# The negated row maximum written straight into one f16 column of the queries, under other score scales

## The edit

The scales of the first layer's scores go from 512 x 256 to 4 x 8, those of the second from 64 x 1024 to 1 x 16, and the columns of ones beside the keys are 1.0 in place of 4096. The row-maximum instruction writes the negated maximum as f16 directly into one extra column of the queries; the two instructions that split it into a high and a low column go, with their tile and two semaphores. The second turning waits for the row maxima. Besides, the tanh of the gates moves from the start of ScalarE's program to its step 2, and the three small scalings made from it on VectorE to step 5.

```diff
-X_SCALE, W_SCALE, M_SCALE, C_SCALE, H_SCALE = 512.0, 256.0, 4096.0, 256.0, 256.0
-Q1_SCALE, K1_SCALE, V1_SCALE = 64.0, 1024.0, 1024.0
+X_SCALE, W_SCALE, C_SCALE, H_SCALE = 512.0, 256.0, 256.0, 256.0
+
+
+
+Q0_SCALE, K0_SCALE = 4.0, 8.0
+Q1_SCALE, K1_SCALE, V1_SCALE = 1.0, 16.0, 1024.0
...
-    extras0 = extras0[:, :, :, EXTRA0:EXTRA0 + 6].rearrange("p s (g j) (r k) -> p s g j r k", j=2, r=2)
+    extras0 = extras0[:, :, :, EXTRA0:EXTRA0 + 2 * EXTRAS].rearrange("p s (g j) (r k) -> p s g j r k", j=2, r=2)
...
-    negm = sb("negm", [P, 2, 2, 2], F32)
...
-    r_done, max_ok, mhi_ok, m_ok = sem("r_done"), sem("max_ok"), sem("mhi_ok"), sem("m_ok")
+    r_done, max_ok = sem("r_done"), sem("max_ok")
...
-            pool.memset(extras0[:, 0, :, :, :, 2], LIFT0)
-            pool.memset(extras0[:, 1, :, :, :, 2], LIFT0).then_inc(q0_const, 1)
+            pool.memset(extras0[:, 0, :, :, :, 1], LIFT0)
+            pool.memset(extras0[:, 1, :, :, :, 1], LIFT0).then_inc(q0_const, 1)
...
-            act.activation(cx[:, 0], ctx[:, :, :], ACT.Copy, scale=W_SCALE).then_inc(cx_hi, 1)
-            act.wait_ge(gates_in, 32)
-            act.activation(tanh_g[:, :], g_raw[:, :], ACT.Tanh).then_inc(gates_ok, 1)
+            act.activation(cx[:, 0], ctx[:, :, :], ACT.Copy, scale=K0_SCALE).then_inc(cx_hi, 1)
             act.wait_ge(q0_const, 1)
             q0_high(0)
             for k in range(4):
...
                 if i == 2:
                     q0_high(1)
+                    act.wait_ge(gates_in, 32)
+                    act.activation(tanh_g[:, :], g_raw[:, :], ACT.Tanh).then_inc(gates_ok, 1)
...
             def row_max(n):
-                width = S if n < UNITS0 else P * (1 + (n - UNITS0) // G1)
+
+                st, g = divmod(n, KV0) if n < UNITS0 else divmod(n - UNITS0, G1)
+                width = S if n < UNITS0 else P * (1 + st)
                 for r in range(2):
+                    to = (extras0[:, st, g, :, r, 0] if n < UNITS0 else
+                          q1[:, st, G1 * g + 2 * r:G1 * g + 2 * r + 2, 3 * D1])
                     dve.wait_ge(r_done, 2 * n + r + 1)
-                    dve.tensor_reduce(negm[:, n % 2, r], pR[r][:, :, 0:width], AX.X, ALU.max,
-                                      negate=True).then_inc(max_ok, 1)
-
-            def put_max(n):
-
-                dve.wait_ge(max_ok, 2 * n + 2)
-                if n < UNITS0:
-                    st, g = divmod(n, KV0)
-                    hi, lo = (extras0[:, st, g, :, :, k].rearrange("p j r -> p r j") for k in range(2))
-                    src = negm[:, n % 2]
-                else:
-                    st, g = divmod(n - UNITS0, G1)
-                    hi, lo = (q1[:, st, G1 * g:G1 * g + G1, 3 * D1 + k] for k in range(2))
-                    src = negm[:, n % 2].rearrange("p r j -> p (r j)")
-                dve.tensor_scalar(hi, src, 1.0 / M_SCALE, None, ALU.mult).then_inc(mhi_ok, 1)
-                dve.wait_ge(mhi_ok, n + 1)
-                dve.scalar_tensor_tensor(lo, src, 1.0 / M_SCALE, hi, ALU.mult, ALU.subtract).then_inc(m_ok, 1)
+                    dve.tensor_reduce(to, pR[r][:, :, 0:width], AX.X, ALU.max, negate=True).then_inc(max_ok, 1)
...
-            dve.wait_ge(gates_ok, 1)
-            for k, (column, scale) in enumerate(((2, C_SCALE * W_SCALE), (1, V1_SCALE * W_SCALE), (3, H_SCALE * W_SCALE))):
-                dve.tensor_scalar(gscale[:, k:k + 1], tanh_g[:, column:column + 1], 1.0 / scale, None,
-                                  ALU.mult).then_inc(gscale_ok, 1)
             dve.memset(bias[:, :], 0.0).then_inc(bias_ok, 1)
             q1_out(0)
             q1_out(1)
             row_max(0)
-            put_max(0)
             q1_out(2)
             row_max(1)
-            put_max(1)
             normalise(1)
             for i in range(STEPS0):
                 if i + 2 < UNITS0:
                     row_max(i + 2)
-                    put_max(i + 2)
                 if i + 3 < UNITS0:
...
+                    dve.wait_ge(gates_ok, 1)
+                    for k, (column, scale) in enumerate(((2, C_SCALE * W_SCALE), (1, V1_SCALE * W_SCALE),
+                                                         (3, H_SCALE * W_SCALE))):
+                        dve.tensor_scalar(gscale[:, k:k + 1], tanh_g[:, column:column + 1], 1.0 / scale, None,
+                                          ALU.mult).then_inc(gscale_ok, 1)
                     dve.wait_ge(bias_hi_ok, 1)
...
-                    pe.wait_ge(m_ok, n + 1)
+                    pe.wait_ge(max_ok, 2 * n + 2)
```

More of the change, by code:

```diff
@@ L48 @@
 EXTRA0 = R0 + 3 * D0
+EXTRAS = 2
 V0 = D0 + 1
@@ L411, in clear_q1 @@
                 pool.wait_ge(q1_zero, st + 1)
-                pool.memset(q1[:, st, :, 3 * D1 + 2:3 * D1 + 3], LIFT1).then_inc(q1_const, 1)
+                pool.memset(q1[:, st, :, 3 * D1 + 1:3 * D1 + 2], LIFT1).then_inc(q1_const, 1)
             pool.memset(wscale[:, :], W_SCALE).then_inc(wscale_ok, 1)
@@ L438, in _ @@
                     pool.wait_ge(kst1_zero, 1)
-                    pool.memset(kst1[:, :, :, 3 * D1:3 * D1 + 3], M_SCALE).then_inc(kst1_const, 1)
+                    pool.memset(kst1[:, :, :, 3 * D1:3 * D1 + EXTRAS], 1.0).then_inc(kst1_const, 1)
                     pool.memset(vst1[:, :, :, 0, D1:], 1.0)
@@ L493, in q0_high @@
                 src = xn[:, st, :].rearrange("p (h d) -> p h d", d=D0)
-                act.activation(q0[:, st, :, 0:D0], src, ACT.Copy, scale=X_SCALE).then_inc(qhi_ok, 1)
+                act.activation(q0[:, st, :, 0:D0], src, ACT.Copy, scale=Q0_SCALE).then_inc(qhi_ok, 1)
             def keys_out(name, dst):
@@ L522, in exps @@
                     act.wait_ge(o_done, UNIT_OF[u - P_SLOTS] + 1)
-                scale = (D0 ** -0.5 / (X_SCALE * W_SCALE) if n < UNITS0 else D1 ** -0.5 / (Q1_SCALE * K1_SCALE))
+                scale = (D0 ** -0.5 / (Q0_SCALE * K0_SCALE) if n < UNITS0 else D1 ** -0.5 / (Q1_SCALE * K1_SCALE))
                 act.activation(p_hi[:, u % P_SLOTS], pK[u % 2][:, :], ACT.Exp, scale=scale)
@@ L641, in _ @@
                             act.wait_ge(kst1_const, 1)
-                            product_high((kind, c), kst1[:, c, :, 0:D1], K1_SCALE / W_SCALE ** 2, kst1_hi)
+                            product_high((kind, c), kst1[:, c, :, 0:D1], K1_SCALE / (W_SCALE * K0_SCALE), kst1_hi)
                         else:
                             act.wait_ge(vst1_const, 1)
-                            product_high((kind, c), vst1[:, c, :, 0, 0:D1], V1_SCALE / W_SCALE ** 2, vst1_hi)
+                            product_high((kind, c), vst1[:, c, :, 0, 0:D1], V1_SCALE / (W_SCALE * K0_SCALE), vst1_hi)
                 if i == 5:
@@ L789, in q0_low @@
                 dve.scalar_tensor_tensor(q0[:, st, :, D0:2 * D0], xn[:, st, :].rearrange("p (h d) -> p h d", d=D0),
-                                         X_SCALE, hi, ALU.mult, ALU.subtract)
+                                         Q0_SCALE, hi, ALU.mult, ALU.subtract)
                 dve.tensor_copy(q0[:, st, :, 2 * D0:3 * D0], hi).then_inc(qlo_ok, 1)
@@ L842, in divide0 @@
                 dve.wait_ge(gates_ok, 1)
-                dve.tensor_scalar(rec[:, :], rec[:, :], tanh_g[:, 0:1], 1.0 / W_SCALE, ALU.mult, ALU.mult).then_inc(rec_ok, 1)
+                dve.tensor_scalar(rec[:, :], rec[:, :], tanh_g[:, 0:1], 1.0 / K0_SCALE, ALU.mult, ALU.mult).then_inc(rec_ok, 1)
                 dve.wait_ge(rec_ok, st + 1)
@@ L992, in _ @@
             for r in range(2):
-                ins = dve.memset(kst0[:, :, :, r, EXTRA0 + 3 * r:EXTRA0 + 3 * r + 3], M_SCALE)
+                at = EXTRA0 + EXTRAS * r
+                ins = dve.memset(kst0[:, :, :, r, at:at + EXTRAS], 1.0)
             ins.then_inc(kst0_const, 1)
             dve.wait_ge(cx_hi, 1)
-            dve.scalar_tensor_tensor(cx[:, 1], ctx[:, :, :], W_SCALE, cx[:, 0], ALU.mult, ALU.subtract).then_inc(cx_lo, 1)
+            dve.scalar_tensor_tensor(cx[:, 1], ctx[:, :, :], K0_SCALE, cx[:, 0], ALU.mult, ALU.subtract).then_inc(cx_lo, 1)
             dve.wait_ge(cx_lo, 1)
@@ L1032, in _ @@
                         hi = kst1[:, c, :, 0:D1]
-                        product_low(("k", c), kst1[:, c, :, 2 * D1:3 * D1], hi, K1_SCALE / W_SCALE ** 2, c + 1, kst1_hi)
+                        product_low(("k", c), kst1[:, c, :, 2 * D1:3 * D1], hi, K1_SCALE / (W_SCALE * K0_SCALE), c + 1, kst1_hi)
                         dve.tensor_copy(kst1[:, c, :, D1:2 * D1], hi).then_inc(kst1_dup, 1)
@@ L1036, in _ @@
                     for c in range(ST):
-                        product_low(("v", c), vst1[:, c, :, 1, 0:D1], vst1[:, c, :, 0, 0:D1], V1_SCALE / W_SCALE ** 2,
+                        product_low(("v", c), vst1[:, c, :, 1, 0:D1], vst1[:, c, :, 0, 0:D1],
+                                    V1_SCALE / (W_SCALE * K0_SCALE),
                                     c + 1, vst1_hi)
@@ L1103, in _ @@
                     row_max(UNITS0 + s - 1)
-                    put_max(UNITS0 + s - 1)
                 if 0 <= s - WEIGH1 < G1:
@@ L1143, in _ @@
```

(1 more changed line is left out.)

## What the kernel has to compute

```python
x = x + tanh(g_xattn[0]) * L0_xattn(layernorm(x), ctx, ctx)      # 32 heads, 8 kv heads, D = 16
x = x + tanh(g_ffn[0])   * L0_ffn(layernorm(x), ...)              # 8 experts, top 2, gelu
x = x + tanh(g_xattn[1]) * L1_xattn(layernorm(x), ctx, Wq, Wkv_expand, Wout)   # 16 heads, D = 32, causal
x = x + tanh(g_ffn[1])   * L1_ffn(layernorm(x), ...)              # silu(gate) * up, 2048 wide
# inside an attention
scores = einsum('bkgsd,bktd->bkgst', qh, kh) / sqrt(D)
attn = softmax(scores, axis=-1)
out = einsum('bkgst,bktd->bkgsd', attn, vh)
```

## Baseline

| what | value |
|---|---|
| time, median of 3 | 282.27 us |
| profiled execution, slowest core: span | 279.6 us |
| PE busy | 218.5 us, 78% |
| DVE busy | 205.7 us, 74% |
| ACT busy | 161.3 us, 58% |
| POOL busy | 102.4 us, 37% |
| chain that ended last, by engine | DVE 41%, PE 37%, ACT 11%, issue 6%, DMA 3% |
| of it, DVE negm L808 (row maximum) | 7% |
| of it, DVE qst L824 and DVE qst L822 (the two parts put) | 3% and 3% |
| of it, DMA g_raw<-in_g_ffn (the gates' load) | 3% |

### Its profile

The page is one execution under the profiler, slowest core; times in us unless marked ns, Lnnn a source line. Parts: engine busy times, 40 slices in busy tenths (PEclk is TensorE's granted clock), DMA queues, the critical chain, the costliest instruction groups (busy, mean ns, idle before and its releaser), DMA issues.

```text
span 279.6 us, 4622 instructions; the slowest of 8 cores (275.1 to 279.6 us)
## 1 busy us (share of the span) xinstructions
PE 218.5 (78%) x1748; PEld 122.6 (44%) x1748; DVE 205.7 (74%) x356; ACT 161.3 (58%) x267; POOL 102.4 (37%) x91
## 2 busy tenths in 40 slices
PE   3345884576689797787967989798749989999995
PEld 3223543444455453233424644344336644444441
DVE  6467999989869979857897698689898658322221
ACT  2447879676478875056554597578664755415131
POOL 2314745574535666151285160007861520000000
PEclk9999999555569979599995799999997999999999
DMA  5910223240004440472174255046544200000000
GB/s 110 307 50 1 87 80 139 75 154 0 2 0 152 150 150 4 150 225 79 46 249 157 76 178 200 0 150 225 176 138 147 72 2 2 0 38 0 2 0 38
DMA packets 9357, 26.63 MB, mean 95 GB/s; under 512 B 2406, under 2 KB 2662, under 8 KB 9336
## 3 DMA queue, kind: packets, MB, share of 16 engines
q1 hardware_dynamic: 8904, 26.31, 28.7%
q10 hardware_dynamic: 432, 0.04, 0.1%
HBM read 25.82 MB, written 0.52 MB: 94 GB/s over the span
## 4 chain that ended last, share of the span: by engine, by line
DVE 41%; PE 37%; ACT 11%; issue 6%; DMA 3%; POOL 2%; ACTq 0%; DVEq 0%
PE pM L1343 15%; PE pO L1343 7%; DVE negm L808 7%; DVE w_big L779 7%; DVE qst L824 3%; ACT w_big L478 3%; DVE qst L822 3%; PE pM L1333 3%; DMA g_raw<-in_g_ffn 3%; PE pT L1364 2%; DVE acc L939 2%; DVE rows L864 2%; PE pT L1249 2%; PE pR L1261 2%; ACT rows L534 2%
## 5 line engine op out<-in xcount | busy, mean ns | idle before, releaser
L1343 PE MATMUL pM<-w_big,hid 128*128 128x512 f16 x360 | 92.2, 401 | 3.0 <-DVE w_big L779 2.5
L404 POOL TENSOR_TENSOR p_lo<-p,p_hi 128x512 f16<-128x512 f32 x44 | 55.5, 1271 | 60.5 <-ACT p L527 60.2
L1343 PEld LDWEIGHTS pM<-w_big,hid 128*128 128x128 f16 x360 | 34.5, 101 | 41.4 <-issue 9.1
L1249 PE MATMUL pT<-ident,qst 128*128 128x128 f16 x128 | 19.1, 265 | 35.8 <-DVE qT L796 22.8
L779 DVE SCALAR_TENSOR_TENSOR w_big<-stage,w_big 128x1024 f16<-128x1024 f32 x27 | 38.1, 1427 | 0.6 <-ACT w_big L478 0.5
L524 ACT ACTIVATE p_hi<-pK 128x512 f16<-128x512 f32 x44 | 26.6, 605 | 15.4 <-PE pK L1282 6.8
L478 ACT ACTIVATE w_big<-stage 128x1024 f16<-128x1024 f32 x32 | 33.2, 1061 | 3.6 <-DMA stage<-in_weights 3.6
L808 DVE TENSOR_REDUCE negm<-pR 128x2 f32<-128x512 f32 (+1 forms) x48 | 29.3, 639 | 7.1 <-PE pR L1269 4.3
L1249 PEld LDWEIGHTS pT<-ident,qst 128*128 128x128 f16 x128 | 10.1, 110 | 47.6 <-DVE qst L824 33.3
L392 POOL TENSOR_TENSOR stage<-stage,wscale 128x1024 f32<-128x1024 f32 x8 | 18.6, 2329 | 24.8 <-ACT w_big L478 9.8
L527 ACT ACTIVATE p<-pK 128x512 f32<-128x512 f32 x44 | 26.8, 609 | 0.0
(11 more groups left out here) (165 smaller groups left out, 399.9 us busy)
## 6 DMA issues: line engine op xcount, KB each, us to landing
stage<-in_weights SPq DMA_DIRECT2D x47, 512.0 KB, 4.1
x<-in_x SPq DMA_DIRECT2D x2, 256.0 KB, 5.4
out<-x SPq DMA_DIRECT2D x2, 256.0 KB, 2.0
sel<-in_sel SPq DMA_DIRECT2D x1, 320.0 KB, 6.8
ctx<-in_ctx SPq DMA_DIRECT2D x1, 128.0 KB, 2.2
ident<-in_ident ACTq DMA_DIRECT2D x1, 32.0 KB, 2.2
big_ident<-in_big_ident SPq DMA_DIRECT2D x1, 32.0 KB, 5.0
mask_row<-in_mask_row SPq DMA_DIRECT2D x1, 32.0 KB, 5.5
```

The costliest lines, as they stand in the source:

```text
L404: pool.tensor_tensor(p_lo[:, u % P_SLOTS], p32[:, u % RAW_SLOTS], p_hi[:, u % P_SLOTS], ALU.subtract).then_inc(plo_ok, 1)
L1249: ins = pe.transpose(to[:, k * P:(k + 1) * P], src, ident[:, :])
L1343: ins = pe.matmul(to[:, 0:w.shape[-1]], cols[:, p, k, :], w[:, q, k, :], start=(first and k == 0 and i == 0), stop=(last and k == KC - 1 a ...
```

## On the chip

New time over old: 0.942, so faster.

The kernel after took 265.55 and 266.01 us in its two undisturbed runs (the median of all four is 270.22 us), beside 281.92 to 282.85 us before: a ratio of 0.942, 95% interval 0.939 to 0.946, some 16.3 us less.

A forecast was written before the change was run, and what follows sets the result against it. VectorE was taken to bound the kernel in the attention units. The terms 3 + 4.5 + 4 + 2 + 0.6, about 14 us off, were said to give 268.5 us, with a range of 262.5 to 275.

The forecast's parts named there:

- VectorE bounds the attention units: Attention units: VectorE busier than any other engine, 19.39 of 20 us from 30 to 50 us, 18.54 from 50 to 70.
- TensorE would stand next at this clock: Units from 50 to 70 us: at a granted clock of 0.50 TensorE limits next, so 4 to 5 us are gained.
- the second put waited for GpSimd and not for its operand: Unit at 60 us: second put takes 1.00 us against 0.18 for the first, ending when GpSimd's p_lo ends.
- not all of the 24.4 us comes back: VectorE in the attention units: of 24.4 us removed busy time, only about 14 us come off the kernel.
- the way to the other side: Stall passes to a VectorE weight split, ScalarE and splits hold step times: 283 us; chances 0.03 within 0.3%, 0.02 slower.
- start: Kernel start: gates' load held ScalarE until 8.84 us, normalised rows were there about 0.6 us earlier: 0.6 us gained.
- the units from 30 to 50 us: Attention units there: ScalarE already holds 16.98 of 20 us, so at most 3 us gained.
- those from 50 to 70 us: Attention units there: each takes about 4 us and loses some 1.2; 4 to 5 us gained, 4.5 in the sum.
- the units before and after these: Attention units before 30 and from 70 to 86 us: estimated at 4 us gained together.
- second layer: Eight units of the second layer: 2 us gained, weight splits on ScalarE and VectorE taking up the rest.
- The gates' load: Kernel start: it held ScalarE until 8.84 us, about 0.6 us after the normalised rows; moving its use gains 0.6 us.

## Afterwards

### Why the prediction was right

**The outcome and its main cause.** The kernel went from 282.1 to 265.8 us; forecast was 268.5 us, 262.5 to 275. The main cause is that 48 VectorE instructions of four elements (two puts for each of 24 units, the maximum's high and its low part), which stood between the row maximum and the second turning of the queries, no longer wait for GpSimd. With two such instructions put back behind every pair of maxima, reading a constant tile in SBUF, the kernel took 293.48 us beside 293.38 us of the kernel before on that chip: no gain left. With the same two reading PSUM it took 279.72 us, on a chip where before took 293.69 and after 275.76 us. So of 17.9 us, 14.0 us (78%) are waits tied to the SBUF operand, and 4.0 us the instructions' own length with their signals. The trace of before counts about the same: 22 of the 48 were stretched, by 15.9 us together, and each of these ended 0.03 to 0.04 us after a GpSimd instruction.

**That VectorE bounds the attention units** held: three units went from 11.60 to 8.85 us, both at a granted clock of 0.50, when VectorE's 10.55 us fell to 7.88 us. That TensorE would stand next at this clock did not: in the 8.85 us ScalarE is busy for 8.00, VectorE 7.88 and GpSimd 7.82 us, TensorE for 7.02 us.

**That the second put waited for GpSimd and not for its operand** held. One put took 1.00 us and ended with GpSimd's subtraction of the exponentials; reading PSUM, all 48 stand-ins take 0.16 us, 32 of them wholly within a GpSimd instruction. The Trainium skill, "SBUF — State Buffer", section "Who interferes with whom", says that a VectorE instruction with two SBUF inputs, against a GpSimd instruction that reads SBUF, or one in a two-port mode such as tensor_scalar can enter, shares a port pair with GpSimd, and that whoever comes second fully blocks. This case agrees: both forms of the put are stretched with SBUF operands (up to 2.07 us), and waiting GpSimd instructions are seen as well (two subtractions in 2.97 us where 2.3 is their length). The same section says that tensor_reduce does not contend on trn2; the 48 row maxima of after lie between 0.42 and 0.70 us, by their width, and none is stretched, though 32 of them began within a GpSimd instruction.

**That not all of the 24.4 us comes back, because the next VectorE instruction meets GpSimd instead**, was the way to the other side, forecast at 283 us. (24.4 us is what the 48 instructions had held of VectorE.) It happened in small: VectorE's busy time fell by 18.4 us, so 6.0 us went into other instructions, net. The residual add of the second tile took 2.50 us in place of 0.69 us, behind GpSimd's weight split, and over the stretch that it opens 0.7 us of the gain was lost. The row maximum reads PSUM and does not stretch, and the copies behind it read PSUM too; so most of the stall had nowhere to go.

**The terms of the sum**, forecast against the traces: start 0.6 us, 0.3; the units from 30 to 50 us at most 3, 1.7; those from 50 to 70 us 4.5, 4.5; the units before and after these 4, 6.3 (3.1 and 3.2); second layer 2, 3.5; and 0.7 us is lost between the two layers' attentions, which had no term. Together (the parts are rounded) it is 14 against 15.4 in the profiled spans and 16.3 in the times; the errors of the terms partly cancel. (The terms add to 14.1 us, and 282.3 less 14.1 is 268.2, not 268.5.) The units before 30 us and the second layer's were taken too low: in the second layer a put had stood 2.07 us behind GpSimd, on the path, and in the first units before, four of the five second puts took 1.00 to 1.11 us, which could have been read from the same trace. The 1.7 us is the profiled core's, and its clock has a part in it: it ran that stretch at a granted clock of 0.66, where the core profiled before had 0.94. Six other cores of after, at 0.74 to 0.89, gained 2.5 to 3.3 us over their own spans before, so the forecast of at most 3 us was about right. In another trace of after, too, the one core at 0.66 took 20.0 us for it and the others, at 0.69 to 0.88, 17.8 to 18.9 us; before, where VectorE was busy for 21.0 of 21.6 us, a core at 0.74 was as fast as one at 0.90 (21.1 us).

**The gates' load**, 3% of the chain before, was forecast at 0.6 us because the normalised rows came only that much earlier. With the load alone put back the kernel took 276.27 us beside 275.76 us. It held.

**The clock** does not explain the gain: the three units above had 0.50 in both kernels, and the spans of before and after on dies of like clock (277.6 us at 0.901 and 260.5 us at 0.908, medians of die 0) differ by 17.1 us, where the times differ by 16.3.

**One SBUF operand or two.** Other VectorE instructions of these traces tell which property of a put brings the wait. One that takes one f32 operand from SBUF and one from PSUM began within a GpSimd instruction 36 times on the 8 cores of before and after and always took 0.67 to 0.69 us, as elsewhere:

```profile
193.44 2.46 POOL L394 TENSOR_TENSOR w_big<-stage,w_big 128x1024 f16<-128x1024 f32 x1
193.83 0.67 DVE L970 SCALAR_TENSOR_TENSOR y<-y,pM 128x512 f32<-128x512 f32 x1
194.44 2.55 DVE L779 SCALAR_TENSOR_TENSOR w_big<-stage,w_big 128x1024 f16<-128x1024 f32 x1
```

The weight split right behind it, with both operands in SBUF, took 2.55 us in place of 1.22. So the second put waited because both of its operands lay in SBUF, and the stand-in with one f16 operand there did not. The first put has a single operand in SBUF and waited all the same, but a reciprocal with a single SBUF operand did not (0.35 us within a GpSimd instruction 24 times on these cores, and 0.35 us elsewhere). Nor did the scalings of the gates, one element in each partition, in after (0.14 us, begun within a GpSimd instruction 24 times). So with a single operand its place in SBUF is not enough; whether the kind of instruction or its form decides, the traces do not separate. Also open is how the 14 us divide between the first and the second put, as neither was put back alone.

### What to carry to other kernels

Look at the longest and the median of tiny VectorE instructions: where four elements take now 0.18 us and now 1 us, see what GpSimd is doing at their end. If the instruction sits on the path, have the PSUM-reading one before it write the final form, or let it read PSUM; here the operand's place alone was worth 14 of 18 us. Count an instruction's wait as gain only where the next VectorE instructions read PSUM, because one that works in SBUF may inherit it: here 6.0 of 24.4 us went that way. When two traces are compared stage by stage, compare the granted clock of the stage too: in one stretch here the profiled core, at 0.66, was 1.4 us or more behind six others at 0.74 to 0.89.

### What the runs showed of the hardware

- A VectorE instruction of 128x4 elements is 0.16 to 0.18 us long, with its f32 operand in SBUF or in PSUM; behind a GpSimd subtraction of 128x512 elements (1.15 us) the SBUF form takes up to 1.17 us, and behind one of 128x1024 elements (2.12 us) up to 2.07 us.
- Begun within a GpSimd instruction, these were stretched: a subtraction or split with both operands in SBUF (weight split 2.55 in place of 1.22 us), a scaling of four elements, an f16 copy inside SBUF (1.38 and 1.78 us in place of 0.28 in after). These were not: row maxima from PSUM (0.42 to 0.70 us), an instruction with one operand in SBUF and one in PSUM (0.67 to 0.69 us), a reciprocal from SBUF (0.35 us), a scaling of one element from SBUF (0.14 us).
- The wait goes both ways: GpSimd's two subtractions took 2.97 us in after, when they began during VectorE's weight split of 47.01 to 48.77 us, and 2.3 us otherwise.
- Which of the two puts waited changed from unit to unit (0.18 and 1.00 us before; 1.00 and 0.16 us at 51.70 us with the stand-ins in SBUF): it is the one that starts after GpSimd's instruction has.
- A core's span goes with its granted clock: of the kernel before, cores at 0.88 or more had a median of 277 to 278 us in the profiled run and on both chips of the experiments, and cores under 0.85 had 290 to 291 us on these two chips, where the kernel took 293.4 and 293.7 us.
